# A fused attention and slot-mixture kernel: new instruction orders, PSUM homes and waits, and other idle products in the fill

**Profiler page.** The page is one execution under the profiler, slowest core; times in us unless marked ns, Lnnn a source line. Parts: engine busy times, 40 slices in busy tenths (PEclk is TensorE's granted clock), DMA queues, the critical chain, the costliest instruction groups (busy, mean ns, idle before and its releaser), DMA issues.

```text
span 586.7 us, 10630 instructions
## 1 busy us (share of the span) xinstructions
PE 557.2 (95%) x3774; PEld 490.7 (84%) x3774; DVE 490.4 (84%) x922; ACT 465.4 (79%) x1244; POOL 471.4 (80%) x462
## 2 busy tenths in 40 slices
PE   7937999999999999999999999999999999999986
PEld 7926788888989988888989988878889888888775
DVE  4787889999899898999998999988989999888530
ACT  3135888888889888888889888877898888887763
POOL 5777888998899988998899988888999888985200
PEclk9976999999999999999999999999999999999999
DMA  4000000000000000000000000001000000010000
GB/s 116 10 19 13 15 19 11 19 28 27 28 28 28 19 25 12 28 28 28 28 27 22 26 25 13 27 28 28 28 28 18 28 13 25 19 36 10 11 10 18
DMA packets 16825, 14.29 MB, mean 24 GB/s; under 512 B 2850, under 2 KB 16644, under 8 KB 16772
## 3 DMA queue, kind: packets, MB, share of 16 engines
q1 hardware_dynamic: 14708, 12.76, 7.2%
q10 hardware_dynamic: 2064, 0.86, 0.6%
HBM read 5.25 MB, written 4.19 MB: 16 GB/s over the span
## 4 chain that ended last, share of the span: by engine, by line
PE 77%; ACT 9%; DVE 6%; POOL 3%; issue 2%; DMA 2%; SPq 1%; POOLq 0%; DVEq 0%
PE banks L1028 15%; PE banks L1019 9%; PE banks L892 9%; PE banks L894 8%; PE banks L893 8%; PE banks L1041 8%; PE banks L999 4%; PE banks L873 3%; PE banks L973 3%; PE banks L974 2%; PE banks L1008 2%; PE banks L955 2%; DMA out_dram<-res 2%; DVE prod L1302 1%; ACT disp_t L595 1%
## 5 line engine op out<-in xcount | busy, mean ns | idle before, releaser
L1028 PE MATMUL banks<-w_c,hid 128*128 128x128 f32 x1024 | 124.7, 275 | 1.4 <-ACT hid L501 1.4
L1028 PEld LDWEIGHTS banks<-w_c,hid 128*128 128x128 f32 x1024 | 121.1, 192 | 2.2 <-ACT hid L501 2.2
L316 POOL TENSOR_TENSOR kv_lo<-kv,kv_hi 128x1152 fp32r<-128x1152 f32 x31 | 81.7, 2635 | 15.9 <-ACT kv_hi L476 15.9
L1302 DVE TENSOR_TENSOR prod<-banks,E 128x768 f32<-128x768 f32 x96 | 85.9, 947 | 4.0 <-PE banks L974 4.0
L1316 DVE TENSOR_REDUCE banks<-prod 128x288 f32<-128x2304 f32 x32 | 81.5, 2546 | 0.0
L375 POOL TENSOR_TENSOR kv<-kv,kv_prev 128x1024 f32<-128x1024 f32 x31 | 74.4, 2401 | 2.2
L1041 PEld LDWEIGHTS banks<-proc,comb 128*128 128x128 f32 x512 | 62.0, 191 | 15.9 <-DVE prod L1302 7.5
L501 ACT ACTIVATE hid<-banks 128x512 f32<-128x512 f32 x128 | 70.8, 616 | 2.5 <-PE banks L894 1.9
L211 POOL TENSOR_TENSOR kv<-E 128x1024 f32<-128x1024 f32 x32 | 68.8, 2149 | 2.2 <-ACT E L476 2.1
L211 POOL TENSOR_TENSOR kv_prev<-prev 128x1024 f32<-128x1024 f32 x31 | 66.4, 2141 | 1.9 <-DMA prev<-E 1.9
L1019 PE MATMUL banks<-disp,xn 128*128 128x512 f32 x128 | 63.0, 615 | 1.6 <-ACT disp L476 1.5
(11 more groups left out here) (140 smaller groups left out, 1553.3 us busy)
## 6 DMA issues: line engine op xcount, KB each, us to landing
X<-in_L_attn_x_dram SPq DMA_DIRECT2D x32, 128.0 KB, 2.1
out_dram<-res SPq DMA_DIRECT2D x32, 128.0 KB, 1.9
prev<-E SPq DMA_DIRECT2D x32, 112.0 KB, 2.1
w_in<-in_L_ffn_w_dram ACTq DMA_DIRECT2D x2, 256.0 KB, 4.7
prev<-E SPq DMA_DIRECT2D x32, 15.0 KB, 2.0
se_in<-n_L_ffn_slot_embeds_dram ACTq DMA_DIRECT2D x1, 256.0 KB, 3.9
w_in<-in_L_attn_Wq_dram SPq DMA_DIRECT2D x1, 64.0 KB, 2.5
w_in<-in_L_attn_Wk_dram SPq DMA_DIRECT2D x1, 64.0 KB, 2.2
```

What stands on the lines that cost most here:

```text
L316: pool.tensor_tensor(kv_lo[:, :], kv[:, :], kv_hi[:, :].bitcast(F32), ALU.subtract)\
L1028: last = pe.matmul(PR[:, j, :], hid[:, f, j * P:(j + 1) * P], w2_c[:, f, :], start=(f == 0), stop=(f == FJ - 1))
L1302: dve.tensor_tensor(prod[u][:, :, d0 * DIM:d1 * DIM].rearrange("p c (d f) -> p c d f", d=g), CU[k].rearrange("p (o d f) -> p o d f", o=1, ...
```

**Timings so far.**

| what | before |
|---|---|
| median of three runs | 590.99 us |
| profiled execution: time, span | 588.44 us, 586.7 us |
| PE busy | 557.2 us (95%) |
| DVE, ACT, POOL busy | 490.4, 465.4, 471.4 us |
| PE busy from 30 to 45 us | 4.63 us of 15 |
| granted clock, 33 to 36, 36 to 40, 54 to 57.5 us | 0.57, 0.50, 0.53 |
| the low part of the sums of batch 0, on DVE | 18.65 us, for 1.36 us |
| first piece of hidden(0) on the chain of waits | 61.87 us |
| PE busy from 565 to 587 us | 15.11 us of 22 |

**Task.**

```python
def attn(x):                       # 16 heads of 8
    q, k, v = (split_heads(x @ W.T + b) for W, b in ((Wq, bq), (Wk, bk), (Wv, bv)))
    q, k = exp(q), exp(k)
    kv = cumsum(k[..., :, None] * v[..., None, :], axis=1)
    k1 = cumsum(k, axis=1)
    out = einsum('zsD,zsDd->zsd', q, kv) / sum(q * k1, axis=-1, keepdims=True)
    return merge_heads(out) @ Wo.T + bo

def ffn(x):                        # 8 x 64 = 512 slots, hidden 512
    xn, se = rms_norm(x, gamma_x), rms_norm(slot_embeds, gamma_slot)
    logits = einsum('bsd,etd->bset', xn, se)
    dispatch = softmax(logits, axis=1)                 # over tokens
    slots = einsum('bsd,bset->betd', xn, dispatch)
    processed = gelu(slots @ w1) @ w2
    combine = softmax(logits.reshape(b, s, 512), -1)   # over slots
    return einsum('bnd,bsn->bsd', processed, combine)

x = x + layernorm(attn(layernorm(x)))
x = x + layernorm(ffn(layernorm(x)))
```

**Modification.** Tiles get other PSUM banks, so that the four hidden products have banks of their own; waits go where the new neighbours need them. In the steady step PE does the projections ahead of the transposes of att, hidden runs in the order 1, 3, 0, 2, ACT moves `combine_exp` and `xT_high` and takes the GELUs in hidden's order, and DVE takes the maxima by token before those by slot and moves `xT_low` and `attention` behind the next batch's statistics. In the fill, the spin counts are new and more places have them, the fill lists are shorter (the steady step begins at 4 on PE and 5 on ACT), and on DVE `bo_centre` (the bias row) goes ahead of `wo_centre`, whose transpose PE now does after that of att. The product of the output projection waits for the centred wo in place of the bias rows. The diff is cut to its core; the lists of POOL and of the drain are left out.

```diff
         XN = banks[:, 3, 0:SEQ]
-        PT = banks[:, 7, 0:SEQ]
-        CU = [banks[:, 5, 0:DU * DIM], banks[:, 4, 0:DU * DIM], banks[:, 0, 0:DU * DIM]]
-        ND = banks[:, 7, 0:NC * (HD + 1) * NH].rearrange("p (c f h) -> p c f h", c=NC, h=NH)
-        AT = banks[:, 6, 0:SEQ]
+        PT = banks[:, 5, 0:SEQ]
+        CU = [banks[:, 0, 0:DU * DIM], banks[:, 4, 0:DU * DIM], banks[:, 5, 0:DU * DIM]]
+        ND = banks[:, 6, 0:NC * (HD + 1) * NH].rearrange("p (c f h) -> p c f h", c=NC, h=NH)
+        AT = banks[:, 5, 0:SEQ]
         YO = banks[:, 6, 0:NC * YW]
         YB = YO.rearrange("p (c d) -> p c d", d=YW)
         DT = [banks[:, 1, :], banks[:, 7, :]]
-        SL = banks[:, 6, :]
-        HP = [banks[:, 5, :], banks[:, 2, :], banks[:, 5, :], banks[:, 0, :]]
-        PR = banks[:, 5, :].rearrange("p (j d) -> p j d", d=DIM)
+        SL = banks[:, 7, :]
+        HP = [banks[:, 0, :], banks[:, 2, :], banks[:, 5, :], banks[:, 7, :]]
+        PR = banks[:, 7, :].rearrange("p (j d) -> p j d", d=DIM)
         OB = banks[:, 4, 0:NC * YW].rearrange("p (c d) -> p c d", d=YW)
 
...
             def dispatch_exp(n):
-                act.wait_ge(part_ready, n + 1)
+                act.wait_ge(max_ready, n + 1)
                 for j in range(SJ):
                     last = act.activation(disp_t[:, j, :], LBv[:, j, :], ACT.Exp, bias=neg_max[:, j:j + 1], accum_out=disp_sum[:, j:j + 1])
                 last.then_inc(disp_exp, 1)
...
@@ -607,7 +605,10 @@
             @each_batch
             def combine_exp(n, g):
                 if g == 0:
-                    act.wait_ge(lb_shifted, n + 1)
+                    if n == 29:
+                        act.wait_ge(lb_shifted, n + 1)
+                elif g == 1:
+                    act.wait_ge(comb_ready[0], n + 1)
                 act.activation(comb[n % 2][:, 2 * g:2 * g + 2, :], LBv[:, 2 * g:2 * g + 2, :], ACT.Exp)\
                     .then_inc(comb_ready[g], 1)
 
...
@@ -780,69 +672,89 @@
                 dispatch_exp(s - 4)
                 y_squares(s - 3)
                 proc_copy(s - 5)
-                combine_exp(s - 4, 0)
                 dispatch_copy(s - 4, 0)
                 dispatch_copy(s - 4, 1)
                 x1_squares(s - 3)
+                combine_exp(s - 4, 0)
                 slT_high(s - 4)
-                xT_high(s)
                 combine_exp(s - 4, 1)
                 gelu_table(s - 4)
+                xT_high(s)
                 xnT_high(s - 3)
-                gelu(s - 4, 0)
                 o_squares(s - 5)
                 gelu(s - 4, 1)
                 gelu(s - 4, 3)
+                gelu(s - 4, 0)
                 gelu(s - 4, 2)
...
 
         @block.tensor
         def _(pe):
-            def spin(count):
+            def spin(count, bank):
                 for _ in range(count):
-                    pe.matmul(banks[:, 6, 0:P], ident[:, :], ident[:, :], start=True, stop=True)
+                    pe.matmul(banks[:, bank, 0:P], ident[:, :], ident[:, :], start=True, stop=True)
 
             pe.wait_ge(s_const, 7)
...
@@ -895,13 +807,10 @@
 
             @each_batch
             def hidden(n, f):
-                if f == 0:
+                if f == 1:
                     pe.wait_ge(slT_lo_ready, n + 1)
-                elif f == 1:
                     if n == 31:
                         pe.wait_ge(comb_ready[1], n + 1)
-                elif f == 2:
-                    pe.wait_ge(gelu_ready[0], n + 1)
                 cols = slice(f * P, (f + 1) * P)
                 three(HP[f], w1_hi[:, cols], w1_lo[:, cols], slT_hi[:, :], slT_lo[:, :])\
                     .then_inc(hid_done[f], 1)
@@ -919,6 +828,7 @@
             @each_batch
             def att_transpose(n):
                 pe.wait_ge(att_ready, n + 1)
+                after(pe, gelu_ready[2], n - 2)
                 for c in range(NC):
                     last = pe.transpose(AT[:, c * P:(c + 1) * P], att[:, c, :], ident[:, :])
                 last.then_inc(att_T, 1)
@@ -929,16 +839,14 @@
                     pe.wait_ge(s_wqkv, 1)
                 if c == 0:
                     pe.wait_ge(xT_lo_ready, n + 1)
-                    after(pe, gelu_ready[3], n - 4)
-                elif c == 1:
-                    if n == 4:
-                        pe.wait_ge(xT_lo_ready, n + 1)
+                    after(pe, gelu_ready[0], n - 4)
                 cols = slice(c * P, (c + 1) * P)
                 three(WB[:, c, 0:QKV], xT_hi[:, cols], xT_lo[:, cols], wqkv_hi[:, :], wqkv_lo[:, :])\
                     .then_inc(proj_done[c], 1)
 
             @each_batch
             def part_transpose(n):
+                after(pe, attT_ready, n + 1)
                 pe.wait_ge(part_ready, n + 1)
                 for c in range(NC):
                     last = pe.transpose(PT[:, c * P:(c + 1) * P], part_max[:, c * P:(c + 1) * P], ident[:, :])
@@ -946,9 +854,9 @@
 
             @each_batch
             def attention_out(n):
-                pe.wait_ge(attT_ready, n + 1)
                 if n == 0:
-                    pe.wait_ge(s_b_rows, 1)
+                    pe.wait_ge(s_wo_t, 1)
+                    pe.wait_ge(attT_ready, n + 1)
                 pe.matmul(YO, ones_r[:, :], b_rows[:, :, :].rearrange("p c d -> p (c d)"),
                           start=True, stop=False, skip_group_check=True)
                 for c in range(NC):
@@ -959,15 +867,14 @@
             @each_batch
             def cumulate(n, k):
                 if k == 0:
-                    after(pe, proc_ready, n - 3)
+                    if n in (0, 1):
+                        after(pe, v_copied, n + 1)
                 elif k == 1:
                     after(pe, res_ready, n - 4)
-                    if n == 2:
-                        pe.wait_ge(kv_lo_ready, n + 1)
                 elif k == 2:
                     pe.wait_ge(kv_lo_ready, n + 1)
-                    if n in (0, 1):
-                        after(pe, v_copied, n + 1)
+                    if n == 31:
+                        after(pe, tok_ready, n - 2)
                 d0, d1 = UNITS[k]
                 dst, f = CU[k], slice(d0 * DIM, d1 * DIM)
                 pe.matmul(dst, tri[:, :], kv_hi[:, f], start=True, stop=False)
@@ -983,8 +890,8 @@
 
             @each_batch
             def logits(n):
+                pe.wait_ge(xnT_lo_ready, n + 1)
                 after(pe, gelu_ready[1], n - 1)
-                pe.wait_ge(xnT_lo_ready, n + 1)
                 for j in range(SJ):
                     cols = slice(j * P, (j + 1) * P)
                     last = three(LBv[:, j, :], se_hi[:, cols], se_lo[:, cols], xnT_hi[:, :], xnT_lo[:, :],
...
@@ -995,6 +902,8 @@
             def dispatch_transpose(n, c):
                 if c == 0:
                     pe.wait_ge(disp_scaled, n + 1)
+                elif c == 1:
+                    after(pe, proc_ready, n - 1)
                 for j in range(SJ):
                     last = pe.transpose(DT[c][:, j * P:(j + 1) * P], disp_t[:, j, c * P:(c + 1) * P], ident[:, :])
                 last.then_inc(dispT_done[c], 1)
@@ -1014,7 +923,6 @@
             @each_batch
             def gather_slots(n):
                 pe.wait_ge(disp_ready[1], n + 1)
-                after(pe, x1_ready, n + 1)
                 for c in range(NC):
                     last = pe.matmul(SL, xn[n % 2][:, c, :], disp[:, c, :], start=(c == 0), stop=(c == NC - 1))
                 last.then_inc(slT_done, 1)
...
@@ -1044,101 +955,65 @@
 
             def first_steps():
                 x_transpose(0)
-                spin(12)
+                spin(12, 7)
                 project(0, 0)
-                spin(1)
+                spin(1, 7)
                 project(0, 1)
-                spin(4)
+                spin(4, 7)
                 x_transpose(1)
-                spin(4)
+                spin(29, 7)
                 project(1, 0)
                 project(1, 1)
-                wo_transpose()
-                spin(40)
+                spin(10, 7)
                 cumulate(0, 2)
                 cumulate(0, 0)
                 cumulate(0, 1)
                 x_transpose(2)
-                spin(8)
-                slot_transpose()
+                spin(9, 7)
                 project(2, 0)
                 project(2, 1)
+                slot_transpose()
+                spin(10, 7)
                 att_transpose(0)
+                wo_transpose()
+                spin(9, 7)
                 attention_out(0)
+                spin(4, 7)
                 cumulate(1, 2)
                 cumulate(1, 0)
                 cumulate(1, 1)
                 x_transpose(3)
+                spin(12, 7)
                 xn_transpose(0)
+                spin(11, 7)
                 logits(0)
-                att_transpose(1)
                 project(3, 0)
                 project(3, 1)
+                att_transpose(1)
+                spin(5, 7)
                 part_transpose(0)
                 attention_out(1)
+                spin(4, 7)
```

(181 more changed lines are left out.)

201 lines of the change are left out of this document (53 added, 148 removed).

**After the run.** Change in run time: -0.64%.

The kernel takes 585.03 us (median of four runs, 584.19 to 586.57) where the kernel before takes 590.29 us (four runs too, one more than in the table ahead): a ratio of 0.9936 with a 95% interval of 0.9914 to 0.9958, or 5.3 us faster. Measured once more beside the later experiments it is 583.12 us against 588.49 us, 0.9897 (0.9865 to 0.9929).

What follows compares the result with a forecast made beforehand. TensorE was taken to bound the kernel from the sixth step on (busy 99.31 of 100 us), with waits in the fill. Fill -4.3 us (clock 3.3, first cumulate about 1) and steady part with drain -1 us gave 585.7 us, between 581 and 590.

Steps and rivals of the forecast that it cites:

- The sum, and the time of 585.7 us: Whole kernel: -4.3 us in the fill and -1 us in steady part and drain, for a time of 585.7 us.
- The clock, estimated at 3.3 us: Fill: idle products reach through the stretch of granted clock 0.55, halving PE's work on the chain, 3.3 us together.
- The other terms of the clock: Fill: 1.4 us off logits(0), 0.7 off subtract_max, 0.6 off the cumulate and dispatch transposes.
- The release of the first cumulate: Fill: forty idle products hold cumulate(0); the new counts let go about 1 us sooner.
- The steady part, -1 us with the drain: Steady steps: combine_exp moves where ACT idles 1.22 us, fourth hidden product waits for no bank; -1 us with the drain.
- The projections ahead of att's transposes: Steady step on PE: the prediction states no term or gain for this order.
- The bias row, counted as nothing: Fill, DVE: still behind att(0) and ahead of the output product; only wo's centring moves behind it; nothing counted.
- The strongest way to the other side: Part or second dispatch transpose waits for a copy: 0.3 us in 28 steps, time 595.1 us; chance of slower 0.09.

**Why the prediction was right, and where its steps were not.**

The measured cause of the gain is three things. First, idle products that keep TensorE's clock up in the fill: from the first logits to the first gathering of slots the kernel needs 12.67 us before and 9.97 us after, 2.7 us less. Added alone to the kernel before they bring that stretch to 9.59 us and the time to 0.9954 of it (0.9940 to 0.9969); with the seven late groups, from the transposes of the slots on, left out of the kernel after, the stretch is back at 12.66 us, and the granted clock in it at 0.57 and 0.61. Less what they cost ahead of the logits (0.85 to 1 us), they are worth 1.7 to 1.8 us in the traces. Second, fewer idle products ahead of the first cumulate, which follows the first eviction after 10.96 us instead of 12.48. Third, the new order of the hidden products, which shortens every steady step from 16.40 to 16.31 us; with the old order of hidden put back alone, the step is 16.44 us and the kernel takes 587.03 us where the change takes 583.12. The step is then longer than the 16.40 us before, so the other changes of the step win nothing without this order.

- *The sum, and the time of 585.7 us.* The forecast was -4.3 us for the fill and -1 us for the rest; the measured change is -5.3 us in the first comparison and -5.4 us in the second. In the profiles of before and after, without what comes ahead of the first eviction (it varies by 0.9 us between two profiles of the kernel after), the fill is 1.52 + 0.01 + 2.70 = 4.2 us shorter, and the rest 1.69 us shorter in the steps and 0.70 us longer in the drain, together 1.0 us. That both sums came out this close is partly luck: in the fill one term missed by 0.6 us and another by 0.5 us the other way, and in the rest the steps gave more than the forecast and the drain took it back. The steps gain less than 27 times 0.09 us, because a few disturbed steps per run, in all kernels, take up to 18 us (the last section shows what lies there).
- *The clock, estimated at 3.3 us.* The mechanism held, the size came out at 2.7 us. The step that failed is its share ahead of the logits, 0.6 us off the output product of batch 0: from the first cumulate to the logits the kernel needs 22.39 us before and 22.38 after. The idle products alone, in the kernel before, do shorten this stretch, to 21.84 us, with the pieces of the output product at 0.82 us in place of 1.42, the 0.6 us of the forecast; the new orders without the late idle products shorten it to 21.53 us. Together they win nothing. In the kernel after, the chain of waits goes through GpSimd, not through the output product:

```profile
35.30 2.86 DMA prev<-E
...
38.23 2.14 POOL kv_prev L212
...
40.77 0.72 POOL x_rs L341
```

 The first xn hangs on GpSimd's power behind the outer product of batch 2, and that on the DMA that shifts k and v by a token (the shift). Without the late idle products the chain goes through VectorE, and GpSimd does not wait for the shift, where it waits 1.20 us in the kernel after. The landing of the shift's second part, in the kernel after and without the late idle products:

```profile
q8 instruction: 1, 0.02, 2.1%
...
prev<-E SPq DMA_DIRECT2D x1, 15.0 KB, 2.9
```

```profile
prev<-E SPq DMA_DIRECT2D x1, 15.0 KB, 2.0
```

 It took 2.9 to 3.2 us in the four profiles with the change's late idle products, in each with a 16 KB transfer of the instruction queue beside it, and 2.0 us without them, where such a transfer comes only at 51.3 us and falls on the next batch's shift (3.3 us). Whether it is what makes the shift late was not tested; the last section has the count over all profiles.
- *The other terms of the clock, 1.4 + 0.7 + 0.6 = 2.7 us between the logits and the gathering.* The sum is what was measured, but not term by term. The twelve logits pieces take 1.54 us instead of 2.93, as forecast. The projections behind them, which the forecast left out, fall from 1.72 to 1.05. Yet the exponentials of q and k start only 1.67 us sooner behind the first logits, as ScalarE first waits for GpSimd's sum:

```profile
47.66 1.17 ACT L474 ACTIVATE kv_hi<-kv 128x1152 fp32r<-128x1152 f32 x1 [2.01 <-POOL kv L375]
48.73 0.58 ACT L543 ACTIVATE E<-banks 128x512 f32<-128x512 f32 x1
```

 The subtraction of the maximum gave 0.49 us (the forecast had 0.7, though half of 1.22 is 0.61), the cumulate and the transposes of the dispatch 0.50. That the three add up to the 2.7 us is luck in part.
- *The release of the first cumulate by fewer idle products, about 1 us.* It was 1.52 us. With 25 in place of 29 idle products it moves by another 0.79 us, so the idle products do set it.
- *The steady part, -1 us with the drain, from a better spot for combine_exp and a wait that hidden no longer has.* The size was right by luck and the reason wrong. With the new spot of combine_exp and without that wait, but with the old order of hidden, the step is 16.44 us; and in the kernel before, the fourth hidden product started 0.70 us behind the third as the third did behind the second (0.69), so its wait cost nothing. What holds the step is another wait: the logits write the bank of hidden 1. In the old order the GELU of hidden 1 came second, behind the squares of the output, and ended just too late: the first weight load of the logits waited 0.28 us for it, and the profile puts 6.7 us in 25 such waits to ScalarE. After the change that GELU ends 0.30 us ahead of the load, and no such wait is listed. PE's busy time could not show this: from 100 to 200 us it is 100.00 us before and after. Whether the order needs the new PSUM homes was not run: before, hidden 0 and 2 shared a bank and hidden 2 waited for the GELU of hidden 0, so that 2 could not come right behind 0 without a wait, but an order with hidden 1 first and those two apart was open to the old homes too. The Trainium skill (TensorE: Matmul & The Clock Gate, section "Step-by-step: what each phase is for") says that PE can pull weight loads ahead of products in flight. The rows agree: the first load of the logits starts 0.23 us ahead of its product after (126.67 and 126.90 us) and 0.01 us ahead of it where it waits (130.54 and 130.55 us).
- *The projections ahead of att's transposes.* The prediction gave them no gain of their own, and they have none: alone in the kernel before they leave the step at 16.40 us.
- *The bias row, counted as nothing.* The stretch that it lies in, from the first cumulate to the logits, did not change. The new orders alone shorten it by 0.86 us, as said above; what part of this is the bias row's was not separated.
- *The strongest way to the other side, 0.3 us more in each step from new waits.* The steps became shorter, so these waits have slack there. Only the end is longer: the transposes of the dispatch of batch 29 wait 1.02 us for DVE in the kernel after and have no such wait before, and the stretch from batch 27 to the end is 82.93 to 83.12 us in the five profiles of the new kernel and its variants, 82.34 to 82.45 us in the three of the old one. What in the change does this was not separated.

```profile
530.99 1.09 PE L908 MATMUL banks<-ident,disp_t 128*128 128x128 f32 x8 [1.02 <-DVE disp_t L1292]
```

**What to carry to other kernels.**

In a fill, look at the granted clock of the stretches where TensorE works in short bursts between waits, and price idle products there by the pieces on the chain; but count the time that the idle products themselves hold the real work: eleven of them took 2.62 us at the full clock and 4.25 at a mean clock of 0.57, and ended after what they bridged the wait for. Two changes that each shorten a stretch need not add up: here they won 0.55 and 0.86 us alone and 0.01 together, since the chain moved to another engine. A TensorE that is busy for 100% of a stretch can still lose time in each step (here 0.09 us): look at the waits of the weight loads, and at which earlier tenant of a PSUM bank ends last; where the profile names no releaser, compare the start with the end of each instruction that it waits for. Cut the trace at the same events in both kernels before believing a difference of the spans.

**What the runs showed of the hardware.**

The start of one and the same program part varies by 1 us. The twelve idle products (24 pieces) ahead of the first projection, in the timelines of the kernel before and of the kernel after:

```profile
6.78 2.84 PE L873 MATMUL banks<-ident 128*128 128x128 f32 x24
```

```profile
7.03 3.62 PE L785 MATMUL banks<-ident 128*128 128x128 f32 x24
```

The first eviction comes at 10.94 to 11.96 us in the eight profiles, in no order that follows the kernels; in the second profile of the change it is at 11.06. This spread alone hid 1 us of the change's gain in its first profile. In the kernel before the 24 pieces start 0.11 us apart, in the kernel after 0.21 us apart at first and 0.11 us from 8.70 us on. Two to one is the ratio of the clock's two levels, but that the clock is the cause is inferred from the pieces: the granted clock in the records is 1.00 from 0 to 15 us in both.

In every profile some steps, most of them between the gatherings of batches 6 to 11 and 16 to 22, are 0.2 to 1.7 us longer than the others. In the kernel after, the chain of waits goes there through the landing of a store, which takes 1.9 us in the median:

```profile
198.28 3.31 DMA out_dram<-res
...
201.68 0.62 DVE res L1307 x2
```

The records show what runs beside the late stores. While 39 of the 256 stores of the eight profiles were under way, the queue that the page calls "instruction" moved 16 KB; 26 of these took more than 2.8 us to land, and none of the other 217 more than 2.3. Of the 512 transfers of the shift, 105 have such a transfer beside them and 34 of these took more than 2.8 us, as against 1 of the other 407. That the one slows the other is not shown, as no run moved it alone.
